# Copying the second layer's keys ahead of the first layer's exponential on ScalarE, in a three-layer attention recommender

## The edit

In ScalarE's list for one step, `take_keys(1, past1)` and `exponentials(0, this)` change places. Nothing else is altered: the same instructions, tiles and semaphores.

```diff
                     if past3 is not None:
                         exponentials(2, past3)
-                    if this is not None:
-                        exponentials(0, this)
                     if past1 is not None:
                         take_keys(1, past1)
+                    if this is not None:
+                        exponentials(0, this)
                     if past2 is not None:
                         take_y_high(1, past2)
                     if past3 is not None:
```

More of the change, by code:

```diff
@@ L635, in _ @@
                         exponentials(2, past3)
+                    if past1 is not None:
+                        take_keys(1, past1)
                     if this is not None:
                         exponentials(0, this)
-                    if past1 is not None:
-                        take_keys(1, past1)
                     if past2 is not None:
```

## The program it belongs to

```python
B, NUM_NUM, NUM_CAT, VOCAB = (2048, 13, 26, 1250)
E, L, H = (64, 3, 2)                      # width, layers, heads
F = NUM_NUM + NUM_CAT                     # 39 tokens a sample
def _interact(x, wq, wk, wv, wo, wres):
    Q, K, V = ((x @ w.T).reshape(b, f, H, D) for w in (wq, wk, wv))
    scores = jnp.einsum('bqhd,bkhd->bhqk', Q, K) / jnp.sqrt(jnp.float32(D))
    attn = jax.nn.softmax(scores, axis=-1)
    out = jnp.einsum('bhqk,bkhd->bqhd', attn, V).reshape(b, f, e)
    return out @ wo.T + x @ wres.T
num_emb = num_features[:, :, None] * W_num[None] + b_num[None]
cat_emb = cat_tables[jnp.arange(NUM_CAT), cat_features]
x = jnp.concatenate([num_emb, cat_emb], axis=1)
for l in range(L):
    x = _interact(x, W_Q[l], W_K[l], W_V[l], W_O[l], W_Res[l])
logits = x.reshape(B, -1) @ W_final.T + b_final
return jax.nn.sigmoid(logits.squeeze(-1))
```

## The kernel as it stood

| what | value |
|---|---|
| time, median of 3 runs | 281.29 us (280.86 to 282.95) |
| profiled execution: span on the page's core (core 1) | 278.8 us |
| spans of cores 0 to 3 | 275.1, 278.8, 273.4, 279.6 us |
| spans of cores 4 to 7 | 269.8, 268.7, 268.6, 269.6 us |
| mean granted TensorE clock, cores 0 to 3 / 4 to 7 | 0.975 / 0.972 |
| TensorE matmul busy | 251.7 us (90%), 2655 instructions |
| ScalarE busy | 223.4 us (80%), 556 instructions |
| VectorE busy | 220.5 us (79%), 624 instructions |
| GpSimd busy | 154.7 us (55%), 187 instructions |
| chain that ended last | PE 83%, issue 5%, DVE 4%, ACT 3% |

### Profiler output for the unedited kernel

The page is one execution under the profiler, slowest core; times in us unless marked ns, Lnnn a source line. Parts: engine busy times, 40 slices in busy tenths (PEclk is TensorE's granted clock), DMA queues, the critical chain, the costliest instruction groups (busy, mean ns, idle before and its releaser), DMA issues.

```text
span 278.8 us, 7152 instructions; the slowest of 8 cores (268.6 to 279.6 us)
## 1 busy us (share of the span) xinstructions
PE 251.7 (90%) x2655; PEld 233.0 (84%) x2655; DVE 220.5 (79%) x624; ACT 223.4 (80%) x556; POOL 154.7 (55%) x187
## 2 busy tenths in 40 slices
PE   4385999999999999999999999999999999999851
PEld 4374889998898898998988989989989999998641
DVE  6442658889888998898898988988989989889751
ACT  1325589989898998998988989989989989998730
POOL 6886447376484684764845748648558534202230
PEclk9997799999999999999999999999999999999965
DMA  3000000000000000000000000000000000000000
GB/s 72 12 14 14 10 10 9 9 12 8 6 8 9 12 9 8 11 9 6 12 8 11 7 8 9 11 9 7 12 11 6 8 6 2 4 0 4 0 0 0
DMA packets 3651, 2.66 MB, mean 10 GB/s; under 512 B 2230, under 2 KB 3490, under 8 KB 3618
## 3 DMA queue, kind: packets, MB, share of 16 engines
q0 software_dynamic: 2752, 1.73, 3.5%
q1 hardware_dynamic: 617, 0.28, 0.5%
q10 hardware_dynamic: 249, 0.20, 0.4%
HBM read 2.20 MB, written 0.00 MB: 8 GB/s over the span
## 4 chain that ended last, share of the span: by engine, by line
PE 83%; issue 5%; DVE 4%; ACT 3%; DMA 2%; POOL 1%; another core or an unknown queue 1%; POOLq 0%; DVEq 0%; ACTq 0%
PE ps_s L362 21%; PE ps_key L321 18%; PE ps_y L377 15%; PE ps_val L321 11%; PE ps_t L353 7%; PE ps_y L321 6%; PE ps_worth L321 4%; DMA tok_cat<-in_tables,row_sb 1%; PE ps_x L312 1%; POOL tok_cat L214 1%; ACT probs L603 1%; DMA cat_sb<-in_cat 1%; ACT keys L523 1%; DVE den L670 1%
## 5 line engine op out<-in xcount | busy, mean ns | idle before, releaser
L214 POOL DMA_INDIRECT tok_cat<-in_tables,row_sb x86 | 85.3, 992 | 29.7 <-issue 19.1
L252 POOL TENSOR_TENSOR gain<-probs,worth 78x468 f32<-78x468 f32 (+1 forms) x22 | 30.5, 1384 | 84.0 <-ACT worth L523 84.0
L362 PE MATMUL ps_s<-keys,x_diag 128*78 128x78 f32 x774 | 67.9, 238 | 5.1 <-issue 5.0
L362 PEld LDWEIGHTS ps_s<-keys,x_diag 128*78 128x78 f32 x774 | 62.3, 153 | 9.2 <-issue 8.9
L595 ACT ACTIVATE mix<-ps_t,same 117x312 f32<-117x312 f32 (+1 forms) x132 | 60.7, 521 | 3.9 <-PE ps_t L353 3.8
L688 DVE TENSOR_REDUCE top<-ps_s 78x6 f32<-78x234 f32 x129 | 45.4, 390 | 20.8 <-PE ps_s L362 19.1
L603 ACT ACTIVATE probs<-probs 78x468 f32<-78x468 f32 (+1 forms) x66 | 38.3, 584 | 20.9 <-DVE probs L695 14.5
L670 DVE TENSOR_REDUCE den<-probs 78x12 f32<-78x468 f32 (+1 forms) x66 | 40.9, 623 | 12.3 <-ACT probs L603 10.5
L377 PE MATMUL ps_y<-mix,vals 117*64 117x117 f32 x688 | 45.0, 272 | 0.7 <-ACT mix L595 0.5
L695 DVE TENSOR_TENSOR probs<-ps_s,top 78x234 f32<-78x234 f32 x129 | 45.0, 387 | 0.1
L321 PE MATMUL ps_key<-x_hi,key_hi 128*128 128x234 f32 (+1 forms) x132 | 42.6, 323 | 2.5 <-DVE x_lo L709 2.2
(11 more groups left out here) (105 smaller groups left out, 490.3 us busy)
## 6 DMA issues: line engine op xcount, KB each, us to landing
tok_cat<-in_tables,row_sb POOLq DMA_INDIRECT x86
key_in<-in_w_key ACTq DMA_DIRECT2D x1, 144.0 KB, 2.9
val_in<-in_w_val SPq DMA_DIRECT2D x1, 144.0 KB, 3.3
res_w<-in_wres_t SPq DMA_DIRECT2D x2, 32.0 KB
num_in<-in_num ACTq DMA_DIRECT2D x1, 52.4 KB
fin_in<-in_w_fin SPq DMA_DIRECT2D x1, 41.8 KB
cat_sb<-in_cat SPq DMA_DIRECT2D x1, 27.1 KB
fin_b<-in_b_fin ACTq DMA_DIRECT2D x1, 0.3 KB
```

Source lines behind the costliest of these rows:

```text
L214: pool.indirect_dma_start(out=tok_cat[:, c, n // T, n % T, :], out_offset=None, in_=tab_rows, in_offset=bass.IndirectOffsetOnAxis(ap=row_s ...
L362: last = nc.tensor.matmul(ps_s[0:QROWS, k:k + H * F], x_diag[n][:, g, j, :, :].rearrange("p t q -> p (t q)"), keys[n][:, g, j, :, :].rearr ...
```

## Timing with the edit

New time over old: 1.0201, so slower.

The changed kernel takes 287.84 us (median) against 282.12 us for the kernel before in the same comparison: a ratio of 1.0201, with a 95% interval of 1.0148 to 1.0255. It is slower, by 1.5 to 2.6%. One run in four of each kernel (287.43 and 297.65 us) was slow as a whole; the medians hold them and the ratio does not.

A forecast was written before the change was run, and what follows sets the result against it. TensorE was taken to set the time, with steps of about 11.3 us. Regaining 0.15 to 0.2 us a step over 18 to 22 steps gave 3 to 4.5 us, taken as 4.3: 277.0 us, with 272.5 to 281.0 for 8 in 10.

The forecast's parts named there:

- 0.29 us hole: TensorE's recurring wait ahead of the second layer's scores, 5.8 us in 18 places on core 3; the earlier key copy removes it.
- The low part bounds the gain: TensorE's third-layer keys need VectorE's low part, ending at 143.06, so only about 0.15 to 0.2 us a step returns.
- fits its slack: ScalarE's work after the exponential starts 0.46 us earlier, within its slack, and GpSimd's work starts a little sooner.
- The strongest way to be slower: GpSimd's earlier gathers hold up VectorE's maxima by 0.1 us a step, giving 283.5 us; slower by over 1%: chance 0.05.
- The exponential does not move: ScalarE's key copy, 0.57 us, fits its 1.07 us wait for VectorE's subtraction; the first-layer exponential still starts at 141.19.
- the forecast 4.3 us: Whole-kernel gain taken, from 3 to 4.5 us over 18 to 22 steps; closing the whole hole would give 5.8 us.
- the modelled end (139.78): Time when TensorE had the second layer's keys done, so ScalarE's moved copy should end near 140.7.

## Looking back

### Why the forecast of a faster kernel was wrong

The main cause: the change made GpSimd's product `gain` (the third layer's exponentials times the copied `worth`) start just before VectorE's first-layer normalisation (`probs` times `inv`) on three of the four slower cores, and the normalisation then took 1.3 to 1.6 us instead of 0.63. On core 3 GpSimd was first in 12 of the 13 steps between 70 and 235 us; those steps took 11.51 us, against 11.17 us on average before, and TensorE stood still for 0.33 to 0.44 us in each of them, ahead of the transposes that need the normalised values. Over the whole run core 3 has 16 such steps: by the difference of the two means, an estimate, 16 times 0.34 us is 5.4 of the 6.3 us by which its span grew. With nothing done but a swap of two later copies on ScalarE (`worth` after the first layer's `vals`), so that `gain` starts 0.2 to 0.25 us later against the normalisation on the slower cores, VectorE was first again and the changed kernel took 280.07 us, 0.996 of the kernel before instead of 1.02.

Point by point:

- *TensorE has a 0.29 us hole ahead of the second layer's scores, and the earlier key copy closes it.* Right on the core that was read: TensorE's holes there fell from 5.8 to 1.5 us on core 3. But the hole does not recur on every core. On cores 4 and 7 it was 1.5 us in 3 places already before, and their steps stayed at 10.68 us.
- *The low part bounds the gain to 0.15 to 0.2 us a step.* The size was about right where it can be seen: on core 0, where VectorE was first in 13 of 15 steps, those steps took 10.74 us against 10.96 before, and the core went from 275.1 to 272.2 us. That the low part sets this size was not shown; on core 3 its end moved a little, from 1.87 to 1.77 us after the start of the exponential.
- *What ScalarE does after the exponential starts 0.46 us earlier, which fits its slack and starts GpSimd's work a little sooner too.* This is the step that failed: the sum of the forecast put GpSimd's earlier start at no cost. In one step of core 3 before, the exponential started at 141.19, the normalisation at 142.97 and `gain` at 143.15: 1.78 and 1.96 us later, both counted from the same event along two engines, and VectorE was first in every step. The change took the key copy out of ScalarE's leg. After, the exponential starts at 144.86, `gain` at 146.43 and the normalisation at 146.55: 1.57 and 1.69 us. GpSimd's start came 0.39 us closer and VectorE's only 0.09, so a margin of 0.18 us turned into -0.12 us.
- *The strongest way to be slower: earlier GpSimd work lands on VectorE and holds it up by 0.1 us a step.* The right pair of engines, the wrong instructions and the wrong price: it named the gathers and the maxima, and what happened was `gain` against the normalisation, at 1.52 - 0.63 = 0.9 us. The second-layer normalisation of that core also fell further behind GpSimd's products, at 1.22 us a little later in the same step against 0.86 before.
- *The exponential does not move.* So it was in that step of the changed kernel, where the subtraction ended at 144.81 and the exponential started at 144.86, but not in general. With `gain` held back until the normalisation is done, the old order took 274.3 us and the new one 277.7: on core 7 of the new order the subtraction was done at 149.45, and the exponential started at 150.34, behind a key copy that TensorE had not yet released. This is a second cost, 3.4 us in that pair.

So the moved copy was not worth the forecast 4.3 us even without the collision: with `gain` held back in both orders it lost 3.4 us, and together with the swap of the two later copies it brought 1.5 us.

That a late normalisation costs time whatever the order of the key copy is shown from the other side as well: with ScalarE's order as before and VectorE's normalisation made to wait for `gain`, the kernel took 299.67 us, 6.5% more, and TensorE waited 18.5 us for it on core 7.

The Trainium skill, on the page "SBUF — State Buffer", section "SBUF: two separate sides", says that VectorE and GpSimd share a pair of ports as an exclusive lock: a VectorE operation with two SBUF inputs and a GpSimd operation that reads SBUF exclude each other, and the one that starts first keeps the pair for its whole instruction. The trace agrees: `gain`, first at 146.43, ended at 147.56, and the normalisation that had started at 146.55 ended at 148.07, 0.51 us behind it, where alone it takes 0.63. By that rule the order of the two starts had to be worked out from the two legs, and the trace of the kernel before held both.

Two things stay open. Why holding `gain` back also sped up the kernel before, from 281.54 to 274.32 us, was not isolated. The traces show one difference: the kernel before had a collision of its own, between GpSimd's product `tok_mul` and VectorE's second-layer normalisation, here on core 3:

```profile
147.05 0.41 POOL L223 TENSOR_TENSOR tok_mul<-num_in 78x128 f32<-78x128 f32 x1
147.11 0.86 DVE L681 TENSOR_TENSOR probs<-probs,inv 78x468 f32<-78x468 f32 x1
```

The normalisation ended 0.51 us behind `tok_mul`, as it did behind `gain` above. On every core it started 0.04 to 0.07 us behind (median) and took 0.82 to 0.86 us on average; with `gain` held back it started 0.30 to 0.34 us ahead and took 0.65 to 0.66. That this sets the time is not shown: cores 4 to 7 had the same collision before, at steps of 10.68 us.

And why cores of one die keep the shorter step of 10.68 us while the others run at about 11 us, in the kernel before already, was not tried. One lead: in a step of core 3 before, VectorE's first-layer maxima, waiting for TensorE, started 1.79 us after the first of their scores (138.04 to 139.83), and on core 7 1.04 us after (143.18 to 144.22).

### What to carry to other kernels

When an operation is moved on one engine, follow what it releases on the other engines, and for each pair of instructions that exclude each other work out who will start first from the legs back to their common event. A margin of 0.2 us between two such starts is an accident of the order: fix it with a wait or by placing the release later, before tuning anything ahead of it. And an operation moved into an engine's idle time is only free if its own input is surely there; otherwise whatever stands behind it waits too.

### What the runs showed of the hardware that was not expected

- On core 3 of the changed kernel, the price of losing the start by 0.12 us was 0.9 us for a VectorE instruction of 0.63 us, while GpSimd's, when it lost by 0.01 us, grew by 0.5 us, from 1.13 to 1.63.
- The last product of the second layer's keys ended, by the profile's modelled ends, at 148.71, yet the key copy was released only at 149.88, and the profile still names that product as what it waited for (core 7 of the changed order with `gain` held back). A TensorE result can be later than its row suggests, by 1.17 us in this step; the prediction had taken the modelled end (139.78) as the moment when the keys were there. The cause was not tried.
